# A two-layer decoder with routed experts: side work moved between steps on four engines

## What was changed

No operation is added or removed; operations of side work change their place in the order of their engine. Of the 16 hunks these are the substance:

- ScalarE's copy of the stage (`cosine_act`, `logits_act`) moves from the end of group 2 to group 3, behind the copy of the turned probabilities.
- GpSimd's attention step is handed out whole instead of in two halves, so the scatters of the first expert run have whole steps between them, at every second tile.
- GpSimd fetches groups 0 and 1 together ahead of the sum of group 0. Groups 1 to 4 are fetched and normalised at other steps, and ScalarE's two passes of group 0 come later, the second after the last tile.
- VectorE's slots for part A of layer 0 start one group later; for part B of layer 1 the picks and slots come in pieces of 6 and 5 operations over seven tiles, instead of all picks at tile 8 and nine operations of the slots at tile 9. TensorE's prefix sums for them move from tile 9 to 11. Part A of layer 1 has its slots in pieces of 5.

```diff
@@ attention_act
+                    if g == 3:
+                        (cosine_act if p is first else logits_act)(act, p, i, par)
...
-                    if g == 2:
-                        (cosine_act if p is first else logits_act)(act, p, i, par)
@@ attention_pool
                 beside(i, 1)
-                yield i, 0
...
                 beside(i, 2)
-                yield i, 1
+                yield i
@@ places
-        stats_at = {(15, 0): (1, 0), (16, 3): (1, 1), (18, 1): (2, 0), (20, 1): (2, 1), (20, 3): (3, 0),
+        stats_at = {(14, 3): (1, 0), (16, 2): (1, 1), (18, 1): (2, 0), (20, 1): (2, 1), (20, 3): (3, 0),
-        inner_at = {(15, 3): 1, (19, 1): 2, (21, 1): 3, (24, 0): 4}
-        outer_at = {(18, 0): 1, (21, 2): 2, (23, 2): 3, (26, 2): 4}
+        inner_at = {(15, 2): 1, (19, 1): 2, (21, 1): 3, (24, 0): 4}
+        outer_at = {(17, 2): 1, (21, 2): 2, (23, 2): 3, (26, 2): 4}
@@ TensorE, beside_tiles1
-                if t == 9:
+                if t == 11:
                     pe.wait_ge(later.y, X1)
                     prefix_pe(pe, routes1[1], bank[7])
@@ ScalarE
-                if t == r1B.starts_at + 7:
+                if t == r1B.starts_at + 9:
                     inner0_act(act, fusing, groups[0])
-                if t == r1B.starts_at + 14:
-                    outer0_act(act, fusing, groups[0])
...
             tiles_act(act, moe0, beside_tiles0)
+            outer0_act(act, fusing, groups[0])
...
-                if t == 10:
+                if t == 11:
                     peaks_act(act, routes1[1])
@@ VectorE, beside0
-                if i == 14 and g in (0, 1):
+                if i == 14 and g in (1, 2):
                     go("picks", 6)
-                if (i, g) == (14, 3):
+                if (i, g) == (15, 0):
                     chain["slots"] = route0_dve(dve, routes0[0], bank[6])
-                    go("slots", 5)
                 if i == 15:
                     go("slots", 5)
@@ VectorE, beside_tiles0
-                if t == r1B.starts_at + 4:
+                if t == r1B.starts_at + 5:
                     stats0_dve(dve, fusing, groups[0], 0)
-                if t == r1B.starts_at + 11:
+                if t == r1B.starts_at + 12:
                     stats0_dve(dve, fusing, groups[0], 1)
@@ VectorE, beside_tiles1
-                if t in (4, 6):
-                    go("slots", 2)
                 if t == 8:
                     chain["picks"] = picks_dve(dve, routes1[1], rank1, logged1[1])
-                    go("picks", 20)
-                if t == 9:
+                if 8 <= t < 11:
+                    go("picks", 6)
+                if t == 11:
                     chain["slots"] = route1_dve(dve, routes1[1], bank[7])
-                    go("slots", 9)
-                if 10 <= t < 14:
-                    go("slots", 3)
+                if 11 <= t < 15:
+                    go("slots", 5)
@@ GpSimd, beside_backs
                 if t == 0:
                     some(attention, 2)
-                if t <= 13:
+                if t % 2 == 1 and t <= 11:
                     some(attention, 1)
@@ GpSimd, beside1
+                if (i, late) == (14, 2):
+                    spread0_pool(pool, fusing, groups[1], 0)
                 if (i, late) == (15, 0):
-                    fetch0_pool(pool, groups[2], r1B, range(3))
-                if (i, late) == (15, 1):
-                    spread0_pool(pool, fusing, groups[1], 0)
-                if (i, late) == (16, 1):
+                    fetch0_pool(pool, groups[2], r1B)
+                if (i, late) == (15, 2):
                     full0_pool(pool, fusing, groups[1])
-                    fetch0_pool(pool, groups[3], r1B, range(3))
+                if (i, late) == (16, 0):
+                    fetch0_pool(pool, groups[3], r1B)
+                if (i, late) == (16, 2):
+                    spread0_pool(pool, fusing, groups[1], 1)
                 if (i, late) == (17, 0):
-                    spread0_pool(pool, fusing, groups[1], 1)
-                if (i, late) == (18, 0):
-                    fetch0_pool(pool, groups[4], r1B, range(3))
+                    fetch0_pool(pool, groups[4], r1B)
@@ GpSimd, between the expert runs
-            until(attention, (X0 - 1, 1))
+            until(attention, X0 - 1)
...
-            fetch0_pool(pool, groups[0], r1A, range(groups[0].n))
-            beta0_pool(pool, fusing, groups[0])
+            for group in groups[0:2]:
+                fetch0_pool(pool, group, r1A)
+                if group.i == 0:
+                    beta0_pool(pool, fusing, group)
             sum0_pool(pool, fusing, groups[0])
+            spread0_pool(pool, fusing, groups[0], 0)
             beta0_pool(pool, fusing, groups[1])
-            spread0_pool(pool, fusing, groups[0], 0)
-            fetch0_pool(pool, groups[1], r1A, [0])
             full0_pool(pool, fusing, groups[0])
-            fetch0_pool(pool, groups[1], r1A, [1])
             spread0_pool(pool, fusing, groups[0], 1)
-            fetch0_pool(pool, groups[1], r1A, [2])
             sum0_pool(pool, fusing, groups[1])
```

More of the change, by code:

```diff
@@ L1458, in linked, with fetch0_pool @@
             pool.wait_ge(p.chain, p.links)
-        def fetch0_pool(pool, group, run, which):
+        def fetch0_pool(pool, group, run):
             for k in range(2):
@@ L1464, in fetch0_pool @@
             r = group.route
-            for b in which:
+            for b in range(group.n):
                 nc.gpsimd.indirect_dma_start(
@@ L1802, in beside1 @@
                     chain["slots"] = route1_dve(dve, routes1[0], bank[4 + (LOGGED + 1) % 2])
-                if i == LOGGED + 1 and g < 2:
-                    go("slots", (5, 4)[g])
-                if (i, g) == (X1, 0):
-                    go("slots", 2)
+                if i == LOGGED + 1:
+                    go("slots", 5)
             def beside_tiles1(t):
```

## What the kernel has to compute

```python
x = ln(x + attn0(x))                 # causal, 16 heads of 8
x = ln(x + cosine(x, ctx))           # 128x128 cosine similarities, projected
x = ln(x + moe0(x))                  # see below
x = ln(x + attn1(x))                 # causal, 16 heads
x = ln(x + xattn1(x, ctx))           # cross attention, 16 heads
x = ln(x + moe1(x))                  # 16 experts, top 3, gates normalised

# moe0: 8 experts, top 2, one after the other
gates = softmax(x @ gate_W + gate_b); vals, idx = top_k(gates, 2)
e0 = expert[idx[0]](x)               # relu(x W1 + b1) W2 + b2
e1 = expert[idx[1]](x + 0.5 * e0)
y  = ln(x + vals[0] * e0 + vals[1] * e1) * gamma + beta
```

## Baseline

| | before |
|---|---|
| median of 3 runs | 845.71 us (845.23 to 848.4) |
| profiled execution | 845.71 us, span 843.6 us |
| busy PE, DVE, ACT, POOL | 691.1, 597.6, 568.9, 344.9 us |
| chain that ended last | PE 41%, ACT 17%, POOL 13%, DVE 12%, issue 10%, DMA 5% |

### One profiled run, no edit

How to read it: one execution, slowest core, us unless ns; L and a number is a source line. 1 busy time by engine, 2 the same in 40 slices (tenths; PEclk the granted TensorE clock), 3 DMA queues, 4 the chain that set the end, 5 groups by cost and what they waited for, 6 DMA issues and landing times.

```text
span 843.6 us, 16127 instructions
## 1 busy us (share of the span) xinstructions
PE 691.1 (82%) x4188; PEld 538.2 (64%) x4188; DVE 597.6 (71%) x1671; ACT 568.9 (67%) x2374; POOL 344.9 (41%) x609
## 2 busy tenths in 40 slices
PE   4999999988759866998899999999979779699300
PEld 2777777765648764676666777777657568589300
DVE  3788879888663633687888899999999575244563
ACT  2898888866425544797899999999879535366200
POOL 1123323335553676564532222222228307463483
PEclk9999999999888978999999999999999689899755
DMA  3596000002123337100000000000001114355221
GB/s 100 188 380 208 1 2 1 2 1 60 40 94 101 121 107 267 72 20 1 2 1 2 1 1 1 2 1 2 2 4 44 58 51 134 102 141 145 60 65 41
DMA packets 44417, 55.32 MB, mean 66 GB/s; under 512 B 4068, under 2 KB 39780, under 8 KB 43688
## 3 DMA queue, kind: packets, MB, share of 16 engines
q1 hardware_dynamic: 38104, 40.16, 15.0%
q0 software_dynamic: 5792, 13.41, 5.1%
q10 hardware_dynamic: 432, 0.73, 0.3%
HBM read 38.00 MB, written 28.41 MB: 79 GB/s over the span
## 4 chain that ended last, share of the span: by engine, by line
PE 41%; ACT 17%; POOL 13%; DVE 12%; issue 10%; DMA 5%; DVEq 1%; ACTq 0%; POOLq 0%; SPq 0%
ACT probs L683 10%; PE bank L553 9%; PE bank L1261 5%; PE bank L1269 5%; PE bank L579 5%; PE bank L560 5%; POOL slot_x L1218 4%; ACT probsT_hi L655 3%; DVE neg_max L716 3%; POOL once L1544 3%; PE bank L551 2%; POOL slot_b L1369 2%; PE bank L1253 2%; DMA xq<-slot_x 2%; DVE qg L748 1%
## 5 line engine op out<-in xcount | busy, mean ns | idle before, releaser
L683 ACT ACTIVATE probs<-bank,neg_max 128x128 f32<-128x128 f32 x768 | 273.1, 375 | 60.5 <-DVE neg_max L716 57.7
L553 PE MATMUL bank<-kj,qg 128*128 128x512 f32 x384 | 199.8, 602 | 0.0
L683 ACT ACTIVATION_READ_ACCUMULATOR probs<-bank,neg_max 128x1 f32 x768 | 162.9, 212 | 0.0
L716 DVE TENSOR_REDUCE neg_max<-bank 128x4 f32<-128x512 f32 x192 | 131.9, 687 | 37.1 <-PE bank L553 36.4
L722 DVE TENSOR_TENSOR probsT_lo<-bank,probsT_hi 128x512 fp32r<-128x512 f32 x192 | 131.8, 686 | 23.6 <-ACT probsT_hi L655 21.5
L805 POOL TENSOR_TENSOR v_pad<-v_f,zero_row 128x64 fp32r<-128x64 f32 x96 | 30.3, 337 | 260.3 <-DVE v_f L757 260.2
L1311 ACT ACTIVATE hidT<-bank,wq_buf 128x128 f32<-128x128 f32 x276 | 86.1, 365 | 61.6 <-PE bank L1261 61.4
L560 PE MATMUL bank<-front,probs 128*128 128x128 f32 x768 | 119.1, 278 | 9.1 <-ACT probs L683 7.9
L579 PE MATMUL bank<-probsT_hi,v_pad 128*128 128x256 f32 x384 | 110.1, 368 | 14.4 <-ACT once L1032 10.3
L655 ACT ACTIVATE probsT_hi<-bank 128x512 fp32r<-128x512 f32 x192 | 118.8, 619 | 1.5 <-PE bank L560 1.0
L1269 PE MATMUL bank<-pack,hidT 128*128 x552 | 96.6, 301 | 7.4 <-DVE eo L1345 3.3
(11 more groups left out here) (204 smaller groups left out, 1164.1 us busy)
## 6 DMA issues: line engine op xcount, KB each, us to landing
slot_x<-in_zeros SPq DMA_DIRECT2D x2, 2816.0 KB, 40.3
pack<-in_pack SPq DMA_DIRECT2D x1, 5136.0 KB, 17.7
xq<-slot_x SPq DMA_DIRECT2D x19, 256.0 KB, 3.7
slot_y<-eo SPq DMA_DIRECT2D x19, 256.0 KB
pack<-in_pack SPq DMA_DIRECT2D x1, 2568.0 KB, 19.6
slot_x<-in_empty SPq DMA_DIRECT2D x2, 1056.0 KB, 27.1
xq<-slot_x SPq DMA_DIRECT2D x7, 264.0 KB, 3.2
xq<-slot_b SPq DMA_DIRECT2D x7, 256.0 KB, 3.6
```

Source lines behind the costliest of these rows:

```text
L553: nc.tensor.matmul(bank[slot(g, 2)][:], qg[:, par, g, :], kj[:, par].rearrange("p a b -> p (a b)"), start=not layer.causal, stop=True).the ...
L683: ins = nc.scalar.activation(probs[:, g, j, :], bank[slot(g, 2)][:, j * 128:(j + 1) * 128], ACT.Exp, bias=neg_max[:, g, j:j + 1], accum_ou ...
L716: nc.vector.reduce_max(neg_max[:, g, :], sc, AX, negate=True).then_inc(p.max, 1)
```

## Measured

Slower: a run takes 1.2% more time than it did.

The changed kernel takes 858.35 us (855.2 to 860.38) against 846.43 us of the kernel before; over all its 21 runs its median is 856.83 us. The ratio is 1.0122, 95% interval 1.0098 to 1.0146, that is 10.3 us more (8.3 to 12.4). The kernel is slower, and outside the predicted range of 838 to 851 us. The profiled execution took 854.37 us, with a span of 852.2 us against 843.6.

A forecast was written before the change was run, and what follows sets the result against it. Outside the two expert stages it took no single engine as the limit; three hand-overs and the stage copy, -4.5 + 2 + 1.5 + 0.3, gave -0.7 us. It predicted 844.8 us, range 838 to 851.

The forecast's parts named there:

- the new place of ScalarE's stage copy: Attention steps: the copy, moved behind the turned probabilities, fills time before the exponentials; 0 to +0.5 us.
- The routing of part B in the last layer: Last layer: routing cut into chunks, with tiles' copies and additions between them, brings the slots about 2 us later; +2.
- The scatters between whole attention steps: First expert run: whole attention steps ahead of the scatters hold some back by two tiles; about +1.5 us.
- The hand-over to the second attention: Start of second attention: group 1's sum ends some 2 us earlier, the first exponential some 4.5 us earlier; -4.5.
- predicted sum of -0.7 us: Whole kernel: -4.5 + 2 + 1.5 + 0.3 for hand-over, routing, scatters and stage copy; no change to speak of.
- The way to slower that the prediction named: Held scatters stall four row buffers; routing chunks wait for TensorE's prefix, 4 us each; ends at 850 us; slower 0.24.

The follow-up runs named there:

- the idle set: Kernel before plus unused duplicates of the stage copy's two ScalarE operations behind group 3's turned probabilities: 856.35 us, ratio 1.0115; without those between expert tiles 850.72 us, 1.0026.

## Looking back

### Why the prediction was wrong

**The main cause, which the prediction priced at 0 to 0.5 us, is the new place of ScalarE's stage copy.** This copy takes the side results of a step, those of the cosine block or the router's logits, out of PSUM, the accumulator memory. The prediction said that, moved behind the copy of the turned probabilities, the stage copy fills time before the exponentials. It looked at when ScalarE has a gap and not at who waits for the copy. TensorE must see the stage copy finished before it writes the next values (its products of probabilities and V), because both use one PSUM bank. In the new place 0.6 us of another copy stands ahead of it. In the first attention the copy used to end mostly before TensorE came; now the values start, in most steps, 1.42 instead of 1.00 us after the scores, and always 0.25 or 0.26 us after the copy's end. In the second attention TensorE already waited 0.38 or 0.39 us for the copy and now waits 0.87. This recurs in each attention step that makes a copy: the start of a sequence falls behind the kernel before by 4.7 us over eleven steps of the first attention and by 3.9 over eight of the second.

With this one edit in the kernel before, the time rose by 11.9 us (ratio 1.0140, 1.0105 to 1.0175); with it undone in the changed kernel, the ratio to before fell from 1.0122 to 1.0041 and both drifts went away. That it is the wait and not ScalarE's load was shown in the first attention with idle operations of the same kind in the new place, the real copy left in the old one: the ratio to before was 1.0026 (0.9999 to 1.0053), with no drift there. In the second attention the idle operations did cost 1.9 us, since there they are added work that puts 0.31 us more between the exponentials of two groups; the change itself leaves that distance at 1.38 us, and the 0.5 us of longer wait a step is all of its drift.

In the Trainium skill, the page "PSUM — Partial Sum Buffer" (section "PSUM bank collisions raise a hardware error") has the rule to guard PSUM by bank and quadrant with semaphores, not by address. This kernel's wait for the whole bank is of that kind, and the 0.4 to 0.5 us per step are what it costs when the reader is late; no run here let two engines into one bank at once.

**The second miss is a term that the sum did not have: the slots of layer 0's part A start one group of heads later.** The prediction wrote of the routing of the last layer alone. With all of the routing at its new places and nothing else changed, the kernel was 7.4 us slower (ratio 1.0087, 1.0058 to 1.0116), and 5.5 us of the 7.3 in its trace arose between the start of the first attention's last sequence and the second experts. The sends of rows to their slots, 8.8 us of GpSimd before and after, start 0.8 us later, counted from that sequence's start, and a reciprocal root that GpSimd must hand to VectorE, and VectorE on to TensorE, now stands behind them for 7.2 us instead of 3.8: TensorE waited 4.2 us there instead of 1.3, and after that its granted clock was 0.50, the level of 1.2 GHz, for 15 us in which the kernel before had 1.00 and then 0.67. This chain is read from the traces; the early slots were not moved by themselves, and a kernel with before's program in this place lost 2.0 us here in its one trace, so the 5.5 us are uncertain by that much. The page "TensorE: Matmul & The Clock Gate" of the Trainium skill (section "What's actually happening") says that an idle array falls from 2.4 to 1.2 GHz and that nothing lies between; by that rule, the 0.50 after the idle stretch agrees, and 0.55 or 0.67 would be stretches with both levels in them.

**The routing of part B in the last layer was predicted at +2 us** by adding the tiles' own operations to its chunks. VectorE's chain took 12.1 instead of 10.2 us, with the routing alone and in the changed kernel, so that length was right. What it did to the end is less clear: from the first of the last layer's tiles to its part B, four traces with the late routing lost 0.8 to 1.4 us against the kernel before, but the changed kernel's own trace gained 2.2 there.

**The scatters between whole attention steps were predicted at +1.5 us.** Undone, they changed the time by less than the runs can tell (the ratio to before was 1.0137 against 1.0122 and, with the stage copy put back too, 1.0023 against 1.0041); the traces fall behind by 2.0 to 2.2 us from the first to the second experts instead of 4.5 to 4.7, which would make some 2.5 us. The size of this term is not settled, only that it is small.

**The hand-over to the second attention, with the fetches of two groups ahead of the sum, was predicted at -4.5 us.** The first exponential came 6.7 us after TensorE's first operation of that attention instead of 11.1, and alone this part made the kernel 5.6 us faster (ratio 0.9934, 0.9907 to 0.9961). The prediction had it right in kind and nearly in size.

So the predicted sum of -0.7 us (845.0 us by its terms, where 844.8 is written) was short of the copy and of the early slots. The parts measured alone, +11.9, +7.4 and -5.6, sum to +13.7 us, above the 10.3 measured; with intervals of 2 to 3 us on each they can't be said to differ. The whole attention steps between scatters were not measured alone, and an overlap of late copy and late slots before the first tiles was not tried by itself. The way to slower that the prediction named, held scatters and routing chunks that wait for the prefix sums with 4 us each, is not what happened.

### What to carry to other kernels

Before an operation is moved into a gap of its own engine, list who waits for its result and when they come; an operation of 0.7 us that is hidden where it stands can cost each step the wait of another engine. A change of ten small moves should be costed move by move, since here one part gained 5.6 us while two others lost 11.9 and 7.4; undoing parts one at a time, with the same event compared in both traces, found them in a few runs. A drift that grows evenly with the steps points to a wait inside the step, a jump to a place where stages meet.

### What the runs showed of the hardware

- What the profile names as having ended a wait can be wrong where two events end at nearly the same time: it put five of the waits before the values in the first attention down to GpSimd's padded values (1.0 us in total), while the values started 0.25 or 0.26 us after the end of ScalarE's copy each of 14 times, putting that copy back took the drift away, and added load on ScalarE alone did not bring it.
- An operation that is only moved within its engine's order can cost another engine and not its own: the distance between ScalarE's exponentials of two groups stayed at 1.38 us, while TensorE's wait for the copy grew from 0.39 to 0.87 us.
- Extra work on an engine that is idle a third of the time is not free everywhere: the idle set in the attention steps that run between expert tiles, some seven steps of 0.9 us each, came with 6.1 us more from the start of the first attention's last sequence to the second experts, where the same set without them had 0.8.
- A few microseconds of waiting can set TensorE back for longer than they last: with the routing alone at its new places, TensorE waited 4.2 us in all around the last steps of the first attention instead of 1.3, was busy 1.78 us of 5, and its granted clock was at half for the next 15 us, in which it was busy 13.4 us.
